# Reordering the expert stages of two sequences and of successive pairs, and three slots instead of two between the steps of a normalization

### What is the reference?

```python
x = x + 0.5 * _L0_ffn_ref(_layernorm(x), ...)    # experts, first time
x = x + _L0_attn_ref(_layernorm(x), ...)         # causal attention, 16 heads
x = x + 0.5 * _L0_ffn_ref(_layernorm(x), ...)    # experts, second time
x = x + 0.5 * _L1_ffn_ref(_layernorm(x), ...)    # token mixing
x = x + _L1_attn_ref(_layernorm(x), ...)         # chunk-masked attention, 16 heads
x = x + 0.5 * _L1_ffn_ref(_layernorm(x), ...)    # token mixing

# experts: a router of three layers, top 2 of 8 experts, capacity 80 tokens for each
h = relu(x @ rW1 + rb1); h = relu(h @ rW2 + rb2)
scales = softmax(h @ rW3 + rb3)
topk_scales, topk_experts = top_k(scales, 2)
pos = ...                                        # place of a token in its expert's queue
dispatched[e, b, pos] = x                        # a scatter; tokens past the capacity are dropped
eout = relu(dispatched @ eW1 + eb1) @ eW2 + eb2
out = sum(topk_scales * gathered(eout))
```

### What does the change do?

Three things. The empty NEXT steps of a normalization between its statistics, its rows and its transposes grow from two and two to three and three. The ten empty slots ahead of the experts go; instead the norm and router of the next pair's s = 0 are laid between the scatters of this pair's s = 1 and its experts, and its eight scatters go between the experts, one behind each. The transposes of the fetched rows are no longer shared between sequences: each sequence has one fill with four chunks and one with the fifth. Normalizations are renumbered for it, VectorE waits for the next pair's logits ahead of writing the matrix over them, and the fetch waits until its buffer is free.

```diff
-        ARRIVAL = 10
         def norm(d, l, i):
-            return [("stats", d, l, i), NEXT, NEXT, ("apply", d, l, i), NEXT, NEXT, ("turn", d, l), NEXT]
+            return [("stats", d, l, i), NEXT, NEXT, NEXT, ("apply", d, l, i), NEXT, NEXT, NEXT, ("turn", d, l), NEXT]
...
         def dispatch(m, s):
...
-            return steps + [("fetch", m, s), NEXT]
+            return steps
...
         def experts(m):
...
                     steps += [("dt", m, e // 4, c) for c in ((4, 3), (2, 1), (0,))[e % 4]]
+                if m + 1 < len(EXPERTS_PAIR):
+                    steps.append(("send", m + 1, 0, e // NT, e % NT))
             return steps + [NEXT] + [("eo", m, j) for j in range(3)] + [NEXT]
+        def arrived(m, s):
+            return [("xd", m, s, 0), ("xd", m, s, 1)]
...
+        def second(m):
+            return [("fetch", m, 0)] + interleave([NEXT, NEXT] + arrived(m, 0), experts_norm(m, 1) + router(m, 1))
+        def ahead(m):
+            sent = dispatch(m, 1) + [("fetch", m, 1)]
+            if m + 1 < len(EXPERTS_PAIR):
+                sent = interleave(sent + [NEXT, NEXT], experts_norm(m + 1, 0) + router(m + 1, 0))
+            else:
+                sent += 6 * [NEXT]
+            return sent + arrived(m, 1)
         prologue = (experts_norm(0, 0) + interleave(router(0, 0), experts_norm(0, 1))
-                    + interleave(dispatch(0, 0) + [("xd", 0, 0)], router(0, 1))
-                    + interleave(dispatch(0, 1) + [("xd", 0, 1), ("xd", 0, 2)], experts_norm(1, 0) + to_logits(1, 0))
-                    + experts(0) + combine(0, 0) + interleave(prepare(0), from_logits(1, 0))
-                    + combine(0, 1) + [("rep", 0, 1)])
+                    + interleave(dispatch(0, 0) + [("fetch", 0, 0)], router(0, 1)) + arrived(0, 0)
+                    + ahead(0) + experts(0) + combine(0, 0) + prepare(0) + combine(0, 1) + [("rep", 0, 1)])
...
         lay(FIRST, needed(2) - MARGIN - 1,
-            interleave(dispatch(1, 0) + [NEXT, ("xd", 1, 0)], experts_norm(1, 1) + router(1, 1))
-            + dispatch(1, 1) + ARRIVAL * [NEXT] + [("xd", 1, 1), ("xd", 1, 2)] + experts(1) + combine(1, 0) + combine(1, 1))
-        def one_pair(m):
-            return (experts_norm(m, 0) + router(m, 0) + interleave(dispatch(m, 0) + [NEXT, ("xd", m, 0)],
-                                                                   experts_norm(m, 1) + router(m, 1))
-                    + dispatch(m, 1) + ARRIVAL * [NEXT] + [("xd", m, 1), ("xd", m, 2)] + experts(m))
+            second(1) + ahead(1) + experts(1) + combine(1, 0) + combine(1, 1))
...
-            steps = one_pair(m) + combine(m, 0)
+            steps = second(m) + ahead(m) + experts(m) + combine(m, 0)
...
                 def fetch(m, s):
                     sp.wait_ge(sends[s], SENDS * (m + 1))
+                    if s == 0 and m:
+                        sp.wait_ge(*full("comb", m - 1, s))
+                        if m - 1 in MIXED:
+                            sp.wait_ge(mix_end[s], MIXED.index(m - 1) + 1)
                     sp.dma_start(slots[s], sent[s].rearrange("(c p) n -> p c n", p=P)).then_inc(fetched[s], 16)
...
                 def matrix_chunk(m, s, c):
-                    if c == 1:
-                        dve.wait_ge(*full("xd", m, s))
-                        dve.wait_ge(*full("xd", m, PAIR))
+                    if c == SC - 1:
+                        dve.wait_ge(*full("xd", m, s, 1))
+                        if s == 0 and m + 1 < len(EXPERTS_PAIR):
+                            dve.wait_ge(*full("lg", m + 1, s))
```

More of the change, by code:

```diff
@@ L184, in h1_of @@
         def h1_of(m, s):
-            if (m, s) == (1, 0):
-                return free[:, (2 * NC + 1) * T:(3 * NC + 1) * T].rearrange("p (c t) -> p c t", c=NC)
             return spare[s] if m or s == 0 else free[:, 0:NC * T].rearrange("p (c t) -> p c t", c=NC)
@@ L453, in macaron @@
         FIRST_EXPERTS = (0, 1, 2, 4)
-        EXPERTS_LN = (0, 1, 2, 3, 5, 6, 8, 10)
-        MIX_LN = (4, 7, 9, 11, 12, 13, 14, 15)
+        EXPERTS_LN = ((0, 1, 2, 3, 4, 6, 7, 9), (0, 1, 2, 3, 5, 6, 8, 10))
+        MIX_LN = ((5, 8, 10, 11, 12, 13, 14, 15), (4, 7, 9, 11, 12, 13, 14, 15))
         def interleave(a, b):
@@ L495, in dispatch @@
                     steps += [("send", m, s, k, t), ("send", m, s, k, t + 1), NEXT]
-            return steps + [("fetch", m, s), NEXT]
+            return steps
         def experts_norm(m, s):
-            return norm(s, EXPERTS_LN[m], PAIR * EXPERTS_PAIR[m] + s)
+            return norm(s, EXPERTS_LN[s][m], PAIR * EXPERTS_PAIR[m] + s)
         def experts(m):
@@ L514, in mixing @@
         def mixing(r, s):
-            return (norm(s, MIX_LN[r], PAIR * (r % PAIRS) + s)
+            return (norm(s, MIX_LN[s][r], PAIR * (r % PAIRS) + s)
                     + [("mix", r, s), NEXT, ("ck", r, s), ("cr", r, s), NEXT, NEXT, ("cv", r, s), NEXT])
@@ L567, in macaron @@
         lay(FIRST, needed(2) - MARGIN - 1,
-            interleave(dispatch(1, 0) + [NEXT, ("xd", 1, 0)], experts_norm(1, 1) + router(1, 1))
-            + dispatch(1, 1) + ARRIVAL * [NEXT] + [("xd", 1, 1), ("xd", 1, 2)] + experts(1) + combine(1, 0) + combine(1, 1))
-        def one_pair(m):
-            return (experts_norm(m, 0) + router(m, 0) + interleave(dispatch(m, 0) + [NEXT, ("xd", m, 0)],
-                                                                   experts_norm(m, 1) + router(m, 1))
-                    + dispatch(m, 1) + ARRIVAL * [NEXT] + [("xd", m, 1), ("xd", m, 2)] + experts(m))
+            second(1) + ahead(1) + experts(1) + combine(1, 0) + combine(1, 1))
+        MIXED = (3, 5, 6, 7)
         for k, m in enumerate((2, 3, 4, 5, 6, 7), 1):
-            r = {3: 0, 5: 1, 6: 2, 7: 3}.get(m)
-            steps = one_pair(m) + combine(m, 0)
+            r = MIXED.index(m) if m in MIXED else None
+            steps = second(m) + ahead(m) + experts(m) + combine(m, 0)
             if r is None:
@@ L630, in macaron @@
         mix = sem_ring("mix", PAIR)
+        mix_end = sem_ring("mix_end", PAIR)
         ck_sq = sem_ring("ck_sq", PAIR)
@@ L822, in exponentials, with slots_turned @@
                     act.activation(ex_sb[s][:, :, :], ex_sb[s][:, :, :], ACT.Exp).then_inc(ex_out[s], 1)
[L824 to L829, removed]
+                def slots_turned(m, s, g):
+                    lo, hi = (0, BANK) if g == 0 else (BANK, SLOTS_B)
+                    copy_step(xd[:, s, lo:hi], bank(room("xd", m, s, g), 0, hi - lo), "xd", m, s, g)
                 def expert_in(m, e, part):
@@ L940, in norm_stats @@
                 def norm_stats(d, l, i):
-                    if d < PAIR and l in [EXPERTS_LN[m] for m in FIRST_EXPERTS]:
+                    if d < PAIR and l in [EXPERTS_LN[d][m] for m in FIRST_EXPERTS]:
                         dve.wait_ge(x_in[i], 16)
@@ L955, in norm_apply @@
                         dve.wait_ge(k_parts, l)
-                    if d < PAIR and l - 1 in EXPERTS_LN:
-                        dve.wait_ge(sends[d], SENDS * (EXPERTS_LN.index(l - 1) + 1))
+                    if d < PAIR and l - 1 in EXPERTS_LN[d]:
+                        dve.wait_ge(sends[d], SENDS * (EXPERTS_LN[d].index(l - 1) + 1))
                     for t in range(NT):
@@ L1013, in places, with slot_owners @@
                                              row_no[s][:, :, :], ALU.mult, ALU.add).then_inc(rows_in[s], 1)
-                def slot_owners(m, s):
-                    if s == PAIR:
+                def slot_owners(m, s, g):
+                    if g:
                         return
@@ L1068, in mixed @@
                 def mixed(r, s):
-                    l = MIX_LN[r]
+                    l = MIX_LN[s][r]
                     dve.wait_ge(*took("turn", s, l))
@@ L1087, in mix_add @@
                     else:
-                        link(last)
+                        last.then_inc(mix_end[s], 1)
+                        dve.wait_ge(mix_end[s], r + 1)
                 def add_attention(a):
@@ L1173, in router1 @@
                     if c == 0:
-                        pe.wait_ge(*took("turn", s, EXPERTS_LN[m]))
+                        pe.wait_ge(*took("turn", s, EXPERTS_LN[s][m]))
                     by_channels(("h1", m, s, c), rw1_sb[:, c * P:(c + 1) * P], cols(xt[s]))
@@ L1208, in positions, with slots_turned @@
                     ins.then_inc(filled[nth["pos", m, s] % 2], 1)
[L1210 to L1220, removed]
+                def slots_turned(m, s, g):
+                    if g == 0:
+                        pe.wait_ge(fetched[s], 16 * (m + 1))
+                    b = claim("xd", m, s, g)
+                    for i, c in enumerate(range(SC - 1) if g == 0 else (SC - 1,)):
+                        ins = pe.transpose(bank(b, i * P, (i + 1) * P), slots[s][:, c, 0:C], ident[:, :])
+                    ins.then_inc(filled[nth["xd", m, s, g] % 2], 1)
                 def expert_in(m, e, part):
                     if e == 0 and part == 0:
-                        for j in range(1, PAIR + 1):
```

(10 more changed lines are left out.)

### What did one profiled run look like?

The page is one execution under the profiler, slowest core; times in us unless marked ns, Lnnn a source line. Parts: engine busy times, 40 slices in busy tenths (PEclk is TensorE's granted clock), DMA queues, the critical chain, the costliest instruction groups (busy, mean ns, idle before and its releaser), DMA issues.

```text
span 1644.7 us, 25551 instructions
## 1 busy us (share of the span) xinstructions
PE 1350.5 (82%) x8280; PEld 748.6 (46%) x8280; DVE 931.8 (57%) x3688; ACT 711.5 (43%) x1483; POOL 553.7 (34%) x1287
## 2 busy tenths in 40 slices
PE   2877668999799978899799978897989979777785
PEld 1336335544474346444474346443654337343343
DVE  6114446655465465755565556744665465877772
ACT  1222135444444443544444443643444443555453
POOL 1120324333423452334422442434223351344331
PEclk9989779989799989899899989999999989989788
DMA  7000221020302020020202020010201111021100
GB/s 222 7 22 1 82 60 42 12 70 15 90 2 68 24 64 30 12 70 16 90 2 76 18 63 30 28 54 23 81 2 49 34 44 60 1 88 56 41 15 13
DMA packets 49194, 72.97 MB, mean 44 GB/s; under 512 B 7113, under 2 KB 40796, under 8 KB 44454
## 3 DMA queue, kind: packets, MB, share of 16 engines
q1 hardware_dynamic: 41398, 61.72, 12.5%
q10 hardware_dynamic: 3568, 6.22, 1.2%
q0 software_dynamic: 4096, 3.40, 0.8%
HBM read 51.76 MB, written 24.36 MB: 46 GB/s over the span
## 4 chain that ended last, share of the span: by engine, by line
PE 58%; DVE 18%; issue 8%; POOL 5%; ACT 4%; DMA 3%; SPq 1%; POOLq 0%; ACTq 0%; DVEq 0%
PE ps L1143 54%; DVE ps L1109 6%; POOL sent L750 3%; DVE xn L959 2%; PE ps L1155 2%; DMA krep<-k_out 2%; DVE stats L944 1%; PE ps L1343 1%; ACT prob L890 1%; ACT hx L839 1%; POOL prob L781 1%; DVE qmax L1109 1%; DVE mv L947 1%; DVE dispt L1073 1%; DMA k_out<-kparts 1%
## 5 line engine op out<-in xcount | busy, mean ns | idle before, releaser
L1109 DVE CUSTOM_DVE_ANT_0 ps<-ps,mask 128x512 f32<-128x512 f32 (+3 forms) x1024 | 485.8, 511 | 378.0 <-PE ps L1143 375.5
L890 ACT ACTIVATE prob<-ps 128x384 f32<-128x384 f32 (+1 forms) x768 | 391.4, 526 | 406.2 <-PE ps L1143 401.5
L781 POOL TENSOR_SCALAR_AFFINE_SELECT prob<-prob 128x128 f32<-128x128 f32 (+1 forms) x768 | 265.6, 352 | 742.4 <-ACT prob L890 736.8
L1143 PE MATMUL ps<-krep,qrep 96*128 96x512 bf16 (+3 forms) x1024 | 289.4, 325 | 102.2 <-DVE qmax L1109 68.8
L1143 PE MATMUL ps<-qrep,krep 99*128 99x512 bf16 (+3 forms) x1024 | 284.6, 320 | 5.6 <-ACT prob L890 4.3
L1143 PEld LDWEIGHTS ps<-krep,qrep 96*128 96x128 bf16 x1024 | 96.7, 101 | 356.6 <-DVE qmax L1109 194.2
L1143 PE MATMUL ps<-dispt,rw_sb 128*128 128x512 f32 x448 | 202.1, 595 | 1.4 <-ACT dispt L816 0.8
L1143 PE MATMUL ps<-prob,vaug 128*9 128x512 f32 (+3 forms) x2048 | 187.3, 464 | 5.4 <-POOL prob L781 5.4
L750 POOL DMA_INDIRECT sent<-xn,to_row x128 | 126.7, 990 | 67.7 <-issue 35.5
L1109 DVE DVE_READ_ACCUMULATOR2_ANT qmax<- 128x1 f32 x1024 | 143.1, 140 | 0.0
L1143 PEld LDWEIGHTS ps<-dispt,rw_sb 128*128 128x128 f32 x448 | 82.8, 190 | 88.4 <-issue 83.6
(11 more groups left out here) (163 smaller groups left out, 1521.4 us busy)
## 6 DMA issues: line engine op xcount, KB each, us to landing
qrep<-q_out SPq DMA_DIRECT2D x96, 192.0 KB
krep<-k_out SPq DMA_DIRECT2D x96, 192.0 KB
q_out<-qparts SPq DMA_DIRECT2D x16, 384.0 KB, 2.5
k_out<-kparts SPq DMA_DIRECT2D x16, 384.0 KB, 2.5
dispt<-sent SPq DMA_DIRECT2D x16, 342.5 KB, 3.2
ew_sb<-L_ffn_eW ACTq DMA_DIRECT2D x1, 2048.0 KB, 13.6
x<-L_attn_x SPq DMA_DIRECT2D x8, 256.0 KB, 5.0
sent<-xn,to_row POOLq DMA_INDIRECT x128
```

Of the source, the lines that this page charges most:

```text
L781: pool.affine_select(out=v, in_=v, compare_op=ALU.is_ge, fill=0.0, base=0, pattern=blocks_of + [[1, P]], channel_multiplier=-1).then_inc(c ...
L890: act.activation(prob[:, k % PRING, PROB_AT[b]:PROB_TO[b]], bank(B0 + score_bank(k, b), 0, width(b)), ACT.Exp).then_inc(ex, 1)
L1109: ins = dve.tensor_tensor_reduce(out=v, in0=v, in1=mask[:, T - size:T], scale=1.0, scalar=LOWEST, op0=ALU.add, op1=ALU.max, accum_out=qmax ...
L1143: return pe.matmul(o, left, right, start=start, stop=stop, skip_group_check=True)
```

### How fast was the old version?

| | before |
|---|---|
| median of 3 runs | 1645.74 us |
| the profiled execution: its own time / its span | 1646.41 us / 1644.7 us |
| mean granted TensorE clock | 0.909 |
| TensorE matmul busy | 1350.5 us (82%) |
| VectorE busy | 931.8 us (57%) |
| ScalarE busy | 711.5 us (43%) |
| GpSimd busy | 553.7 us (34%) |
| chain that ended last: TensorE / VectorE / issue / GpSimd | 58% / 18% / 8% / 5% |

### What happened to the run time?

New time over old: 0.9586, so faster.

| | before | after |
|---|---|---|
| median of 4 runs each | 1646.49 us | 1577.89 us (1570.8 to 1584.05) |
| profiled execution's span | 1644.7 us | 1573.0 us |
| mean granted TensorE clock | 0.909 | 0.928 |
| TensorE busy | 1350.5 us | 1324.2 us |
| TensorE idle (span less busy) | 294.2 us | 248.8 us |

The ratio is 0.9586, 95% interval 0.9532 to 0.9641: 69 us faster. Of the 71.7 us between the spans, 45.4 are less idle time of TensorE and 26.3 are the same matmuls in less time at a better clock. The profiled execution before had a low clock for its kernel: 39 other executions of the kernel before, taken beside the experiments, lie at 0.908 to 0.923 with a median of 0.916, and the four after at 0.921 to 0.933. So the clock's part is smaller in a usual pair: about 16 us, an estimate from 26.3 us for 0.019 of the clock, and a difference of 0.0115 between the medians.

A forecast was written before the change was run, and what follows sets the result against it. TensorE sets the pace and only its idle time, 294.2 us, can be won. Gains of 48 us less 3, 8 and 8 leave 29 us: 1617 us, range 1592 to 1648 us.

The forecast's parts named there:

- the wider spacing: Normalizations from 240 to 1500 us: each step gets about 1.8 us more, taking 20 us off 33.1 us of waits.
- the fetch: Second pair's first sequence: its fetch arrives late, 10.90 us exposed; scatters leaving during the prologue's experts win 10 us.
- the filled slots: Waits for row maxima, 55.2 us, presumably in slots without side work; the next router there takes 15 us off.
- the matrix waits: TensorE's matrix waits, 10.5 us, lose perhaps 3 us.
- the prologue: Next router's choice no longer hidden in the wait before the first attention's transposes (4.58 us); costs 2 to 4 us.
- the last mixing: Last stretch before the end: 44 empty steps instead of 36 press it into the final slot, a serial chain of some 8 us.
- the clock: A denser TensorE may be granted less clock (mean 0.909, 0.83 from 60 to 120 us); 8 us given back.

### Why the prediction had the side right, and the size and the reasons wrong

The forecast was 1617 us (1592 to 1648), the time is 1577.89 us: faster, but by 69 us and not by 29.

The main cause of the gain is the order of the stages, in two ways that runs took apart. From the second pair to the seventh the eight scatters of the second sequence no longer stand in a burst on GpSimd, and the slots in which the experts waited for them are filled with the next pair's router, so that the rest of the list has more slots. With the burst and four empty slots put back into the kernel after the change, it took 1641.05 us (ratio 0.9985 to the kernel before, 0.9964 to 1.0005): all of the gain given back. With the four empty slots alone it took 1611.56 us, so they carry 34 us and the burst 29 (37 and 28 by the ratios). Of the 34, 16 came with the first three slots (1593.47 us) and 18 with the fourth, at which the limit of side work per slot goes from 10 to 11. In the kernel before, six empty slots instead of ten gave 21 us (1621.41 us, ratio 0.987).

The other half of the change's description, three slots in a normalization instead of two, costs time. Alone in the kernel before it made 1653.69 us (ratio 1.0078, 1.0054 to 1.0101); taken out of the kernel after, it left 1559.51 us (ratio 0.9502), 18 us less than the change as made (14 by the ratios, good to some 10).

The place of the gain agrees. Stretches of the profiled executions in us, bounded by the first score matmul of a head:

| | to head 27 | heads 27 to 187 | heads 187 to 219 | from head 219 |
|---|---|---|---|---|
| before | 317.3 | 923.8 | 191.8 | 211.9 |
| after | 333.7 | 862.0 | 164.6 | 212.8 |
| after, three empty slots put back | 330.8 | 881.5 | 165.3 | 213.8 |
| after, four empty slots put back | 334.2 | 898.0 | 165.4 | 213.3 |
| after, burst and four empty slots put back | 338.6 | 920.8 | 164.0 | 219.4 |
| after, two slots in a normalization | 333.2 | 853.7 | 161.7 | 208.8 |

From head 27 to 187 the change wins 61.8 us, and the burst with the four empty slots gives 58.8 of them back. That leaves 3 us for the rest, in which the wider spacing alone costs 8 (862.0 against 853.7). So what no run undid by itself, such as the split of the transposes of the fetched rows, is worth some 11 us there, an estimate from these rows. Heads 187 to 219 win 27.2 us, where one router has moved out, and the part up to head 27 loses 16.4 us, where one has moved in.

The step that failed is the price of this order. Without its 20 us for the wider spacing the forecast had 9 us left for everything else: 10 for the fetch, 15 for the filled slots, 3 for the matrix waits, less 19 for the prologue, the last mixing and the clock. Everything else measured 1559.51 us, 82 us less than the kernel before by the ratio. The sum had no term for the burst of scatters on GpSimd, and it read the empty slots as waits for row maxima, when their cost was the slots that the side work lacked. That the spacing was counted as 20 us won and cost 14 to 18 hid a part of this.

Point by point:

- "Each step of a normalization gets 1.8 us more; that should take 20 us away" was wrong in kind. The waits for normalized rows, 33.1 us, did vanish, but the long ones did not come from two slots being short: at 594 us TensorE had waited 6.86 us because the normalization's rstd stood behind eight scatters of about 1 us on GpSimd. With the new order and two slots they are gone as well (6.3 us in 10). Three slots in the old order hide them too, and the kernel still gets slower. The spacing puts queries, values and keys of an attention into one slot (waits for the residue of the queries, 7.4 us in 14 where the kernel before has 0.8 us in one). That is less than its cost. The cost lies in stretches without mixing (335.7 us for the two between heads 27 and 123, 325.1 with two slots) and from head 219 to 255 (163.4 and 157.8), and not in the first three with mixing (526.3 and 528.6). Why it does is not shown.
- "The late fetch wins 10 us" held: the wait of 10.9 us is gone, all waits for fetched rows in the backbone are 2.2 us.
- "Waits for row maxima fall by 15 us, since the empty slots are filled" did not hold: they rose from 55.2 to 75.0 us. They rose while the kernel got faster, so they are no measure of what the empty slots cost. Why they rose was not tested.
- "The matrix waits lose 3 us" did not hold: 10.5 before, 12.7 after.
- "The prologue costs 2 to 4 us more": the first score matmul came at 190.8 us instead of 184.8, so 6 us.
- "The last mixing, pressed into the final slot, costs some 8 us" held in kind: it shows waits of 3.15 and 2.20 us in a row near the end, and from head 219 to head 255 the kernel after takes 163.4 us where the one with two slots takes 157.8 (160.9 in the kernel before).
- "A denser TensorE may be granted less clock; 8 us back" had the wrong sign. In the profiled pair the clock rose from 0.909 to 0.928 and the same 8280 matmuls took 1324.2 instead of 1350.5 us: 26 us won instead of 8 lost, 34 of the 43 us that the forecast missed between these two executions. The profiled execution before had a low clock; in a usual pair the win is about 16 us (an estimate from the medians 0.916 and 0.9275). The evidence lay in the profile: three of the four waits for rstd each lay in 10 us at 0.50 of the clock, and the stretch from 60 to 120 us that was quoted for the fear (0.83) is not dense but idle for a quarter of its time. The Trainium skill, "TensorE: Matmul & The Clock Gate", section "What's actually happening", says that the engine is throttled by default and that activity releases it. At these waits the trace agrees: the clock was 1.00 from 580 to 588 us and 0.50 in the next 10.2 us, of which TensorE was busy for 4.21. The sum of the idle time alone does not give the clock, though: it was 0.909 at 294.4 us idle (burst and four empty slots put back) and 0.928 at 248.8 us (after), but 0.920 at 229.6 us (two slots in a normalization) and 0.906 at 280.6 us (six empty slots instead of ten).

What stays open: the 29 us of the burst were not split further between rstd, row maxima and masks, nor from the place of the scatters behind the next router. In the kernel before, moving the attention's normalization ahead of the burst only moved the wait (1635.67 us, ratio 0.998, 0.9952 to 1.0009), and spreading the scatters there gave only half a per cent (1635.87 us), as the fetch then came late (waits of up to 13.1 us). Whether the fourth empty slot costs more because of the limit is argued and not shown: by the ratios the first three cost 20 us and the fourth 17, each good to some 11 us, and three slots in a normalization of the kernel before lift the limit to 22 in the mixing stretches, which got shorter (750.0 us instead of 766.3). Nor was the shift of one router from the last expert stretch to the first tested by itself; heads 187 to 219 take 164.6 us instead of 191.8, and heads 0 to 27 take 142.9 instead of 132.5, with 14.6 us of idle time instead of 26.7.

### What carries over to other kernels?

When the wait of an in-order engine is long (here 6.9 us) and its producer short (a root of 1 us), follow the producer's queue one step back before giving it more distance: distance costs slots, and here taking the burst out of the producer's queue did more. Moving one of the steps behind the burst ahead of it did not help, as the next one waited in its place. In a schedule that packs a fixed number of slots, an empty slot is not free, even where nothing waits in it: three cost 16 us here and a fourth 18. And price the clock with a gain on a bound TensorE, but not at a fixed rate: against the profiled kernel before, every us of idle time taken away came with 0.6 us of faster matmuls in this change (26.3 to 45.4), 0.35 with two slots in a normalization and 0.15 with four empty slots put back.

### What did the runs show of the hardware that was not expected?

The granted clock moved with the schedule: the same 1021 matmuls of one stretch ran at 0.97 in 173.8 us and at 0.93 in 186.8 us with nothing changed but four empty slots a stretch and what they moved. An indirect scatter of 128 rows held GpSimd for 0.99 to 1.00 us on average in all kernels and landed about 2.2 us after it was issued, so eight in a row are some 10.7 us in which GpSimd does nothing else but a few masks of 0.3 to 0.4 us.
